# A graph network's edge pass: the index lists of the gathers are copied two groups ahead instead of one

## The edit

ScalarE fills `idx_s[q]` and `idx_d[q]` for the group two ahead instead of one ahead. Before the loop it copies the lists of groups 0 and 1; in the loop, for group t, those of group t + 2, into the pair of tiles that group t itself used. The list tiles get G more columns, set to zero where they were set before. Nothing changes on the other engines but the widths in `index_lists`.

```diff
+TA = T + 2 * G
...
-    net.src_f = e.sb("src_f", [P, T + G])
-    net.src_u = e.sb("src_u", [P, T + G], U32)
-    net.dst_u = m.sb("dst_u", [P, T + G], U32)
-    net.lo_b = e.sb("lo_b", [P, T + G], BF16)
-    net.hi_b = e.sb("hi_b", [P, T + G], BF16)
+    net.src_f = e.sb("src_f", [P, TA])
+    net.src_u = e.sb("src_u", [P, TA], U32)
+    net.dst_u = m.sb("dst_u", [P, TA], U32)
+    net.lo_b = e.sb("lo_b", [P, TA], BF16)
+    net.hi_b = e.sb("hi_b", [P, TA], BF16)
...
-        digit = t.sb("digit", [P, T + G], I32)
+        digit = t.sb("digit", [P, TA], I32)
...
-                v.memset(net.src_u[:, T:T + G], 0)
-                done(v.memset(net.dst_u[:, T:T + G], 0))
+                v.memset(net.src_u[:, T:TA], 0)
+                done(v.memset(net.dst_u[:, T:TA], 0))
...
             ids(0, 0)
+            ids(G, 1)
             turn(0)
             with Loop(nc, s, GROUPS) as it:
                 for q in TWO:
-                    ids((it * 2 + q + 1) * G, 1 - q)
+                    ids((it * 2 + q + 2) * G, q)
```

## The computation

```python
i, j = (edge_index[0], edge_index[1])          # src, dst
x_i = x[i]
x_j = x[j]
out_i = act(jnp.concatenate([x_i, edge_attr], -1) @ W).reshape(-1, HEADS, DIM)   # act = softplus
out_j = act(jnp.concatenate([x_j, edge_attr], -1) @ W).reshape(-1, HEADS, DIM)
alpha = act((jnp.concatenate([out_i, out_j], -1) * att).sum(-1))
...
msg = out_j * alpha[:, :, None]
aggr = jax.ops.segment_sum(msg, i, num_segments=N_NODES)
```

## Where the time went without the edit

| what | value |
|---|---|
| median of 3 timed runs | 16,008.13 us |
| lowest and highest of them | 16,003.74 and 16,016.64 us |
| span of the profiled execution | 19,109.6 us |
| another time of the profiled execution | none shown |
| GpSimd busy, whole span | 10,203.0 us (53%) |
| TensorE matmul busy, whole span | 7,454.9 us (39%) |
| VectorE busy, whole span | 7,314.8 us (38%) |
| ScalarE busy, whole span | 4,649.4 us (24%) |
| the edge pass in the profile | from 467 to 8,559 us |
| the two gather_sum stages | from 13,065 to 15,509 and 15,792 to 18,220 us |

### Profiler output for the unedited kernel

How to read it: one execution, slowest core, us unless ns; L and a number is a source line. 1 busy time by engine, 2 the same in 40 slices (tenths; PEclk the granted TensorE clock), 3 DMA queues, 4 the chain that set the end, 5 groups by cost and what they waited for, 6 DMA issues and landing times. The chain is left out here.

```text
span 19109.6 us, 144149 instructions
## 1 busy us (share of the span) xinstructions
PE 7454.9 (39%) x27704; PEld 5375.4 (28%) x27704; DVE 7314.8 (38%) x13765; ACT 4649.4 (24%) x8147; POOL 10203.0 (53%) x9774
## 2 busy tenths in 40 slices
PE   1444444444444444440001353495333363323357
PEld 1333333333333333320001353133222232222223
DVE  8454554554445454556111475012222222222221
ACT  4344443444344344431001464000000010000010
POOL 6565666566566656655777202404666626666600
PEclk9666666666666666655555555785555555555568
DMA  0333333333333333344011454362111121111136
GB/s 21 98 103 103 106 106 99 105 100 104 100 104 106 100 104 100 104 95 13 27 27 36 124 183 125 131 229 69 23 22 22 23 84 30 22 22 22 22 108 228
DMA packets 867765, 1601.13 MB, mean 84 GB/s; under 512 B 510485, under 2 KB 518653, under 8 KB 817264
## 3 DMA queue, kind: packets, MB, share of 16 engines
q1 hardware_dynamic: 536176, 1173.07, 19.9%
q0 software_dynamic: 331392, 426.19, 9.5%
HBM read 1091.51 MB, written 505.30 MB: 84 GB/s over the span
## 5 line engine op out<-in xcount | busy, mean ns | idle before, releaser
L1399 POOL DMA_INDIRECT l2s_got<-rel_d,l2s_idx x3232 | 3227.7, 999 | 2761.3 <-POOLq L1396 1780.4
L642 POOL DMA_INDIRECT edge_gath<-h_d,edge_idx_s x1576 | 1675.4, 1063 | 2203.9 <-POOLq L640 1736.2
L1425 PE MATMUL l2s_ps<-l2s_got,l2s_oh 128*128 128x65 f32 (+1 forms) x6464 | 1473.3, 421 | 3396.0 <-PEq L1423 2349.1
L1425 PEld LDWEIGHTS l2s_ps<-l2s_got,l2s_oh 128*128 128x128 f32 x6464 | 1409.0, 330 | 3463.1 <-issue 3463.1
L788 DVE SCALAR_TENSOR_TENSOR edge_rows<-edge_z,edge_soft 128x1024 f32<-128x1024 f32 x784 | 956.5, 1220 | 3662.7 <-issue 1662.5
L730 PE MATMUL edge_at<-edge_upto,edge_oh_loT 128*128 128x49 f32 x3136 | 763.0, 335 | 3171.9 <-issue 1823.9
L1118 POOL DMA_INDIRECT count_d<-all_list_val,all_list_idx x1568 | 1676.1, 1069 | 572.2 <-issue 488.9
L654 POOL DMA_INDIRECT rows_d<-edge_rows,edge_place x1576 | 1628.9, 1034 | 491.1 <-issue 479.4
L646 POOL DMA_INDIRECT edge_gath<-h_d,edge_idx_d x1576 | 1610.1, 1022 | 480.5 <-issue 479.6
L1100 DVE TENSOR_TENSOR net_acc<-net_acc,l2s_ps 128x65 f32 (+1 forms) x3232 | 718.5, 222 | 2957.0 <-issue 2179.1
L730 PEld LDWEIGHTS edge_at<-edge_upto,edge_oh_loT 128*128 128x128 f32 x3136 | 685.6, 257 | 3700.0 <-issue 3648.2
(11 more groups left out here) (342 smaller groups left out, 11092.7 us busy)
## 6 DMA issues: line engine op xcount, KB each, us to landing
at_rows<-rows_d SPq DMA_DIRECT2D x444, 528.0 KB
count_d<-edge_zero SPq DMA_DIRECT2D x196, 1024.0 KB
edge_srow<-in_src SPq DMA_DIRECT2D x197, 512.0 KB
edge_lrow<-lo_d SPq DMA_DIRECT2D x197, 512.0 KB
l1s_cnt<-count_d SPq DMA_DIRECT2D x49, 1600.0 KB, 6.8
l3s_cnt<-count_d SPq DMA_DIRECT2D x49, 1600.0 KB, 6.5
rel_d<-l2t_out SPq DMA_DIRECT2D x100, 768.0 KB, 3.2
l1s_cnt<-count_d SPq DMA_DIRECT2D x49, 1536.0 KB, 6.8
```

Source lines behind the costliest of these rows:

```text
L642: pool.indirect_dma_start(out=gath[q][:, j, 0:D], out_offset=None, in_=net.h0_d, in_offset=bass.IndirectOffsetOnAxis(ap=idx_s[q][:, j:j + ...
L1399: pool.indirect_dma_start(out=got[r][:, j, 0:cols], out_offset=None, in_=table, in_offset=bass.IndirectOffsetOnAxis(ap=idx[i][:, k:k + 1], ...
L1425: ins = pe.matmul(ps[q][:, j, 0:wide], oh[q][:, j, :], got[r][:, j, 0:wide], start=True, stop=True)
```

## Timing with the edit

The edit saved 1.2% of the run time.

The changed kernel takes 15,810.12 us, median of 4 runs (15,791.81 to 15,816.88), against 16,005.93 for the kernel before on the same chip, median of 4 (15,985.93 to 16,016.64). The ratio is 0.9883, 95% interval 0.9872 to 0.9894: about 196 us, 1.2%, less. I had forecast 15,998.5 in a range from 15,880 to 16,030.

What follows compares the result with a forecast made beforehand. GpSimd's own queue was taken to bound the edge pass at about 30.6 us a group. 16,008.1 less 9.6 for the earlier second gather, with 0 for all else, gave 15,998.5 us, range 15,880 to 16,030.

Steps and rivals of the forecast that it cites:

- The large holes are the cost of recording: GpSimd's idle gaps of some 18 us in the profiled edge pass come from recording and are absent in timed runs.
- The account of the 3,101.5 us: Profiled span minus timed median, explained by stretching in edge pass (2,064 us) and gather_sum (768), 91 to 96% in all.
- GpSimd's queue sets the pace at 30.6 us a group: In the edge pass, 16 gathers (20.3 us) and 8 scatters (10.3) issued by GpSimd bound each group.
- The wait has 3.0 us of slack, 1.7 at the loop's head: In the loop, index lists are ready before GpSimd's scatter ends, so removing their wait gains 0.
- The first gather gains 9.6 us: At the pass's start, the second gather follows the first after 0.30 us instead of 9.94, once.
- The wider lists cost nothing: In index_lists, 8 more columns in six tiles cost VectorE below 0.1 us each, taken as 0.
- Nothing waits anew: In the loop, copying lists two groups ahead adds no wait, as the target tiles were already read by a finished gather.
- The profiled span falls to about 18,450, the wait moves to line 652, TensorE's wait for rows falls towards 280 us: Profiled execution: span 663 us shorter, GpSimd's list wait moving to finished rows, TensorE's line 714 wait shrinking from 947.0 us.
- The rival of the thin slack: Later landings overrun the slack at 98 loop heads; 2 us beyond it gives 196 us gain (15,800); chance 0.14.
- The chance of 0.75 for the forecast: Probability given to a timed result of 15,975 to 16,020 us, counted as no change.
- The row at the start of the pass: First gather's end to TensorE's start takes 2.65 us, leaving 0.6 of slack; cited for the thin slack.

## Looking back

### Why the prediction was wrong

**Where the 196 us come from.** The pass is shorter by 6,628.6 - 6,440.3 = 188.3 us. Of that 129.8 - 0.8 = 129.0 is idle time that is gone from the loop, 9.65 the start (9.95 - 0.30), and 197 x (21.874 - 21.561) = 61.7 a faster issue of the gathers; the scatters give 197 x (10.521 - 10.463) = 11.4 back. Sum 189.0. The idle time and the start are shown to be the lists' waits by the experiments with 1 us more and with the loads later. The 61.7 us are placed, and not explained. The DMAs that begin in a product take 494 us more than 0.95 us each would in the kernel before and 445 in the changed one, and the 49 us between them are all but 1 of the 61.7 - 11.4 = 50.3 that gathers and scatters give together. There are as many of them (782 and 784). The product has less left when they begin: 0.68 us on average, not 0.75. Why the phase shifts once GpSimd no longer waits stays open.

The changed kernel still has 39 late landings. GpSimd doesn't wait behind them. The gather of group 62 again in the changed kernel's timeline, its lines of GpSimd, SyncE and TensorE:

```profile
2511.53 1.64 POOL L647 DMA_INDIRECT edge_gath<-h_d,edge_idx_d  x1 [0.30 <-issue]
...
2522.45 0.97 POOL L655 DMA_INDIRECT rows_d<-edge_rows,edge_place  x1 [0.30 <-issue]
2523.72 0.98 POOL L643 DMA_INDIRECT edge_gath<-h_d,edge_idx_s  x1 [0.30 <-issue]
...
2511.19 0.35 SPq L619 DMA_DIRECT2D edge_srow<-in_src  x1
...
2519.60 1.09 PE L716 MATMUL edge_tp<-all_ident,edge_gath 128*128 128x128 f32 x4 [15.11 <-DMA edge_gath<-h_d,edge_idx_d]
```

Loads 1.98 us ahead of the gather's end (2513.17), rows 6.43 us after it, much as before. Yet the next gather starts 0.30 us behind the scatter.

**Step by step.**

- *The large holes are the cost of recording*: right. The same kernel profiled again has 153.5 of the 1,736.2 us.
- *The account of the 3,101.5 us*: right sum, wrong split. I gave the pass 2,064 us of them and gather_sum 768. By the windows it was 8,092 - 6,632 = 1,460 and 4,872 - 4,236 = 636, and some 1,000 lay in stages that I had not counted. That it closed to 91 to 96% was chance, and it hid just the 600 us by which I had the pass too short. I wrote "the accounts leave no hole to speak of". They could not have shown one.
- *GpSimd's queue sets the pace at 30.6 us a group*: the mechanism was right, the term mis-sized. It is 30.84 us without the product and 33.60 in the kernel before: 32.34 of issue, since the DMAs of 1.4 to 2.0 us beside the product are real, 0.66 of idle time from late lists, and two times 0.30 between gather and scatter. I had read 1.27 us from the first gather of the pass, where VectorE had no product yet.
- *The wait has 3.0 us of slack, 1.7 at the loop's head*: this is the step that failed. I took the wait in the loop as worth 0, and it was worth 129.0 us; the phase of GpSimd's queue against the product, which the sum had no term for, gave 50.3 more. The slack holds in three groups of four: with 1 us more the idle time grows by 54 us, not 196. In 45 of 195 groups the rows land after some 6 us instead of 1.6, those where SyncE's loads get ahead of them (seven others are late by 4 us or more, six of them with the loads 0.03 us ahead), and where it is overrun GpSimd waits 2.6 us on average (129.8 us in 49 waits of the loop). I had taken one smooth group of a stretched execution (where the loads stood otherwise to the gather) for all of them.
- *The first gather gains 9.6 us*: right, 9.65. *The wider lists cost nothing*: no run shows a cost. *Nothing waits anew*: right.
- *The profiled span falls to about 18,450, the wait moves to line 652, TensorE's wait for rows falls towards 280 us*: wrong. The span is 15,803.4 because the recording did not stretch this execution. The 59.7 us on the wait for finished rows are 196 times 0.30 us, no wait. TensorE's wait before its transposes is 1,932.5 us, 2,181.7 in the kernel before profiled again: TensorE goes on waiting for a busy GpSimd.
- *The rival of the thin slack* got 0.14 and named the cause, later landings by the loads' traffic. That its 196 us for waits are also the measured gain is luck: the waits of the loop gave 129.0. Nor was it 2 us at each of 98 loop heads, but some 3 us in every fourth group: 39 waits at heads and 10 between. The Trainium skill, "DMA: Bandwidth & Descriptors", Issuing engines are not separate DMA queues, has transfers of all issuers interleave on the same 16 engines; the runs with the loads later agree with it, 52 late landings becoming 1.

The chance of 0.75 for the forecast rested on the account. The row at the start of the pass, where a landing already took 2.65 us, was a stronger sign: it left 0.6 us.

### What to carry to other kernels

When a profiled execution is much longer than the timed runs, its holes may be its own, as nine tenths of the wait on line 640 were here, but its smooth stretches are no proof that the timed runs have none: profile again before a slack of 1 to 3 us is trusted. A gather's landing time isn't a constant: look where bulk loads are issued against its last DMA, and move them out of its way before lengthening a prefetch. Here that alone, with the lists one group ahead, was worth 1.9%, more than the 1.2% of the second group ahead, and both together 2.0%. A queue that issues many small indirect DMAs can be slowed by what runs beside it: look at its longest instructions, at what they have in common, and at what was running when each of them began.

### What the runs showed of the hardware

- An indirect DMA that GpSimd issues in a gather (one row for each of 128 partitions) takes 0.94 to 1.02 us. If it begins while a VectorE product of 128x1024 fp32 with both inputs in SBUF is running, with over 0.2 us of it left, it ends 0.81 to 0.89 us after the product (727 of 727), up to 2.0 us after its own start. If it was running when the product began, it isn't lengthened (696 of 697). Two reductions of one input in place of product and reduction leave 78 of 698 DMAs over 1.4 us, and save 365 us of the changed kernel's pass.
- An addition of the same width and length with one input in PSUM (line 788) lengthens none of the 444 DMAs that begin in it with over 0.3 us left.
- The Trainium skill, "SBUF — State Buffer", Who interferes with whom, has `tensor_tensor` contend with GpSimd's reads but not stall its DMAs, and `tensor_reduce` never contend. On the reduction the traces agree (no DMA that begins in one is longer than 1.01 us); on the product's effect on DMAs they don't.
- With bulk loads issued 1.97 to 1.99 us ahead of a gather's end, and its last DMA slow, the rows land after 5.8 to 6.7 us, in 45 groups of 45, instead of 1.8 at the median. With the loads within half a microsecond of the end, 82 of 88 land in time. With the loads moved to 5.5 us or more behind it, 194 of 195 do.
- One profiled execution of the kernel before was 3,101.5 us longer than its timed runs, another took 16,012.31 us, 13 us above the highest timed run on its chip, with the same instructions.
